# One chunk of a gated delta-rule recurrence: order of projections, Silu, key turn and state updates

### What is the reference?

```python
q = silu(conv(x @ Wq.T)); k = silu(conv(x @ Wk.T)) * DK ** -0.5; v = silu(conv(x @ Wv.T))   # causal, 4 taps per channel
a = sigmoid(x @ Wa.T + ba); beta = sigmoid(x @ Wb.T + bb)
def step(S, ins):                       # S: (b, h, 64, 128), scanned over 512 steps
    q_t, k_t, v_t, a_t, b_t = ins
    read = einsum('bhk,bhkv->bhv', k_t, S)
    err = read - v_t
    S = a_t[:, :, None, :] * S - b_t[:, :, None, None] * k_t[..., None] * err[:, :, None, :]
    o_t = einsum('bhk,bhkv->bhv', q_t, S)
    return (S, o_t)
```

### What was edited?

In each chunk, ACT's part of the second projection slot is put ahead of the first Silu group. The turn of the next chunk's keys, PE's and ACT's, goes from ahead of the second turn of W to behind the third cross product. The two filling matmuls are taken out. The updates of state tiles 0 to 3, in two pairs before with other work between them, are issued together, so `upd_done` counts 2 per chunk and not 3.

```diff
--- before.py
+++ after.py
@@ -411,7 +411,7 @@
 
             @block.tensor
             def _(pe):
-                init((pe, proj_done, NT), (pe, gq_done, 4), (pe, turned_w, 8), (pe, x_done, 3), (pe, upd_done, 3),
+                init((pe, proj_done, NT), (pe, gq_done, 4), (pe, turned_w, 8), (pe, x_done, 3), (pe, upd_done, 2),
                      (pe, xs_done, 2),  (pe, spread_done, 3), (pe, gram_done, 1), (pe, kt_done, 2))
 
         def pe_project(pe, at, slot):
@@ -450,7 +450,7 @@
             for half in range(2):
                 if j == 0:
                     pe.wait_ge(xs_used, at.n(2, 1))
-                elif j == 1:
+                elif j == 3:
                     pe.wait_ge(kt_copied, at.next().n(2, half + 1))
                 else:
                     pe.wait_ge(w_copied, at.n(8, 2 * (j - 1) + half + 1))
@@ -528,7 +528,7 @@
             nxt = at.next()
             pe.wait_ge(bd_ready, nxt.n(1, 1))
             for half in range(2):
-                pe.wait_ge(w_copied, at.n(8, half + 1))
+                pe.wait_ge(w_copied, at.n(8, 5 + half))
                 for i in range(4):
                     g = 4 * half + i
                     mm = pe.transpose(T_PS[half][:, i * P:(i + 1) * P],
@@ -565,10 +565,6 @@
                                    start=False, stop=True, skip_group_check=True)
             mm.then_inc(upd_done, 1)
 
-        def pe_fill(pe, count):
-            for i in range(count):
-                pe.matmul(T_PS[0][:, :], id_sb[:, :], w_q[:, 0, :], start=True, stop=True)
-
         def pe_chunk(pe, at):
             nxt, nwin = at.next(), at.next_window()
             slot = 3 * at.m
@@ -580,7 +576,6 @@
             pe_project(pe, nwin, slot + 1)
             pe.wait_ge(c_copied, at.n(4, 3))
             pe_gq(pe, at, 3)
-            pe_k_rows(pe, at)
             pe_turn_w(pe, at, 1)
             pe_cross(pe, at, 2)
             pe_project(pe, nwin, slot + 2)
@@ -593,18 +588,17 @@
             pe_cross(pe, at, 3)
             pe.wait_ge(c_copied, nxt.n(4, 1))
             pe_gq(pe, nxt, 1)
+            pe_k_rows(pe, at)
             pe.wait_ge(conv_done, nwin.w(NCONV, GROUP_AT[4 * at.m + 3]))
             pe.wait_ge(o_copied, at.n(4, 3))
             pe_spread(pe, at, (0, 1, 4))
             pe.wait_ge(c_copied, nxt.n(4, 2))
             pe_spread(pe, at, (2, 3))
-            pe_fill(pe, 2)
             pe_turn_w(pe, at, 3)
-            pe_update(pe, at, (0, 1))
+            pe_update(pe, at, (0, 1, 2, 3))
             pe.wait_ge(w_copied, at.n(8, 8))
             pe.wait_ge(o_copied, at.n(4, 4))
             pe_spread(pe, at, (5, 6, 7))
-            pe_update(pe, at, (2, 3))
             pe_state_read(pe, at, 0)
             pe_update(pe, at, (4, 5, 6, 7))
             pe_state_read(pe, at, 1)
@@ -688,7 +682,7 @@
 
         def act_state(act, at, f):
             r, b4 = divmod(f, 4)
-            act.wait_ge(upd_done, at.n(3, (1, 1, 2, 2, 3, 3)[f]))
+            act.wait_ge(upd_done, at.n(2, 1 + f // 4))
             s = S[:, 16 * r:16 * r + 16, :].rearrange("p (g b) v -> p g b v", b=4)[:, :, b4, :]
             nc.scalar.activation(s, S_PS[f].rearrange("p (g v) -> p g v", g=4), ACT.Copy).then_inc(s_act, 1)
 
@@ -707,7 +701,7 @@
         def act_k_rows(act, at, first=False):
             nxt = at.next()
             if not first:
-                act.wait_ge(upd_done, at.n(3, 3, back=1))
+                act.wait_ge(upd_done, at.n(2, 2, back=1))
             for half in range(2):
                 act.wait_ge(kt_done, nxt.n(2, half + 1))
                 nc.scalar.activation(k_rows[:, nxt.cp, 4 * half:4 * half + 4, :],
@@ -744,10 +738,9 @@
             act_out(act, at, 0)
             act_coef(act, at, 2)
             act_block_diag(act, own, at)
+            act_project(act, nwin, slot + 1)
             act_silu(act, nwin, group)
-            act_project(act, nwin, slot + 1)
             act_coef(act, at, 3)
-            act_k_rows(act, at)
             act_w(act, at, 1)
             act_out(act, at, 1)
             act_silu(act, nwin, group + 1)
@@ -759,6 +752,7 @@
             act_out(act, at, 2)
             act_silu(act, nwin, group + 2)
             act_coef(act, nxt, 1)
+            act_k_rows(act, at)
             act_w(act, at, 3)
             act_out(act, at, 3)
             for f in range(4):
@@ -959,7 +953,7 @@
 
         def dve_state(dve, at, f):
             r, b4 = divmod(f, 4)
-            dve.wait_ge(upd_done, at.n(3, 3))
+            dve.wait_ge(upd_done, at.n(2, 2))
             s = S[:, 16 * r:16 * r + 16, :].rearrange("p (g b) v -> p g b v", b=4)[:, :, b4, :]
             dve.tensor_copy(s, S_PS[f].rearrange("p (g v) -> p g v", g=4)).then_inc(s_dve, 1)
 
```

### What did one profiled run look like?

One profiled execution on the slowest core, in us unless ns is written; L12 is line 12 of the kernel. 1 busy time (PEld: TensorE's weight loads), 2 busy tenths in 40 slices (PEclk: granted clock), 3 DMA queues, 4 the chain that ended last, 5 costly groups with the idle time before them and its releaser, 6 DMA issues. The chain is left out here.

```text
span 4103.2 us, 73286 instructions
## 1 busy us (share of the span) xinstructions
PE 3361.2 (82%) x25494; PEld 2229.3 (54%) x25494; DVE 2482.1 (60%) x4659; ACT 1820.0 (44%) x3924; POOL 1751.8 (43%) x1911
## 2 busy tenths in 40 slices
PE   4788888888888888869987888989786887878887
PEld 2566666666666666658873435453543535334353
DVE  4677777777777777765556455453635536264452
ACT  3555555555555555544444334342523415143241
POOL 1666666666666666632224132240503214042230
PEclk8899999999999999989998998999998999989898
DMA  5011011111111011123223010100002000000000
GB/s 164 19 30 30 30 30 30 30 30 30 30 30 30 30 30 30 30 94 102 102 92 73 1 22 1 22 1 11 1 6 83 1 32 1 6 27 1 22 1 16
DMA packets 127510, 138.28 MB, mean 34 GB/s; under 512 B 76929, under 2 KB 106769, under 8 KB 120593
## 3 DMA queue, kind: packets, MB, share of 16 engines
q1 hardware_dynamic: 127120, 133.29, 10.6%
HBM read 92.10 MB, written 41.17 MB: 32 GB/s over the span
## 5 line engine op out<-in xcount | busy, mean ns | idle before, releaser
L1583 PE MATMUL f_mm<-f_wqkv,f_X 128*128 128x512 f32 x768 | 365.4, 622 | 95.3 <-ACT f_qk_all L1802 44.9
L1686 PE MATMUL f_mm<-f_cen,f_w 128*128 128x512 f32 x768 | 348.4, 613 | 34.8 <-ACT f_cen L1867 22.4
L1951 POOL TENSOR_TENSOR f_PR<-f_PR,f_rinv 128x1024 f32<-128x1024 f32 (+1 forms) x128 | 215.2, 1681 | 305.5 <-DVE f_rinv L2037 304.3
L902 DVE SCALAR_TENSOR_TENSOR r_conv<-r_p,r_cw,r_conv 128x256 f32<-128x256 f32 x612 | 287.1, 482 | 79.5 <-ACT r_conv L645 64.8
L1583 PEld LDWEIGHTS f_mm<-f_wqkv,f_X 128*128 128x128 f32 x768 | 143.6, 197 | 284.0 <-issue 190.4
L1927 POOL TENSOR_TENSOR f_qk_all<-f_qk_all,f_sqr_rot 128x1024 f32<-128x1024 f32 x64 | 150.4, 2351 | 338.9 <-DVE f_sqr_rot L1993 338.9
L1844 ACT ACTIVATE f_PR<-f_sim,f_nmax 128x256 f32<-128x256 f32 (+1 forms) x512 | 222.2, 446 | 143.8 <-DVE f_nmax L2019 126.9
L1686 PEld LDWEIGHTS f_mm<-f_cen,f_w 128*128 128x128 f32 x768 | 149.5, 196 | 235.1 <-issue 195.8
L1942 POOL TENSOR_TENSOR f_X<-f_x_next,f_X 128x1024 f32<-128x1024 f32 x16 | 30.3, 1897 | 542.0 <-SPq L1744 308.0
L2019 DVE TENSOR_REDUCE f_nmax<-f_sim 128x4 f32<-128x1024 f32 (+1 forms) x128 | 139.6, 1091 | 162.0 <-PE f_sim L1613 157.9
L2092 DVE SCALAR_TENSOR_TENSOR f_hid<-f_mm,f_b,f_gel 128x512 f32<-128x512 f32 x96 | 72.1, 751 | 270.4 <-PE f_mm L1686 240.6
(11 more groups left out here) (232 smaller groups left out, 8705.6 us busy)
## 6 DMA issues: line engine op xcount, KB each, us to landing
g_o_in<-o_d SPq DMA_DIRECT2D x18, 1024.0 KB, 5.5
r_bt<-beta_d SPq DMA_DIRECT2D x17, 1024.0 KB, 7.0
o_d<-r_V SPq DMA_DIRECT2D x16, 1024.0 KB, 4.6
r_btk<-betak_d SPq DMA_DIRECT2D x34, 256.0 KB, 4.8
r_xn_w<-xn_d SPq DMA_DIRECT2D x18, 256.0 KB, 5.8
g_xn_in<-xn_d SPq DMA_DIRECT2D x18, 256.0 KB, 2.8
x_d<-g_x SPq DMA_DIRECT2D x17, 256.0 KB, 3.3
xf_d<-g_xf SPq DMA_DIRECT2D x17, 256.0 KB, 2.0
```

Of the source, the lines that this page charges most:

```text
L902: ins = dve.scalar_tensor_tensor(out=conv[:, s, :, :], in0=src[:, :, tap:tap + WT], scalar=c_w[:, cc, tap:tap + 1], in1=conv[:, s, :, :], ...
L1583: m = pe.matmul(b.ps[:, :], X[:, u, k, off:off + P], w_qkv[:, k, kind * INNER:(kind + 1) * INNER], start=(k == 0), stop=(k == KC - 1))
L1686: m = pe.matmul(b.ps[:, :], w_1[:, k, col:col + P], cen[:, u, k, :], start=(k == 0), stop=(k == KC - 1))
L1951: pool.tensor_tensor(pr, pr, ri, ALU.mult).then_inc(s["scaled"], 1)
```

### How long did it take before?

| | |
|---|---|
| median of 3 runs | 4099.57 us (4092.46 to 4099.87) |
| the profiled execution | 4105.03 us, span 4103.2 us |
| busy PE, DVE, ACT, POOL in the span | 3361.2, 2482.1, 1820.0, 1751.8 us |
| mean granted clock of PE in the span | 0.924 |
| busy PE, DVE, ACT, POOL in 1500 to 1575 us, in the recurrence | 64.58, 60.42, 40.98, 53.43 of 75 us |
| DVE's multiply of the cross product (L936) waits for PE, 150 to 1650 us | 126.9 us in 66 waits, longest 4.5 us |

### What did the forecast say?

A chain crossing engines in each of 32 chunks was taken as the bound. Terms 2.0 + 1.5 + 2.0 - 1.5 gave about 4.0 us, cut to 3.0; 32 x 3.0 is 96 us: 4004 us, range 3955 to 4055.

### Faster or slower?

The kernel now needs 1.0% less time.

The changed kernel takes 4052.72 us (median of 6 runs, 4042.68 to 4065.24), against 4096.01 us of the kernel before in 6 runs beside it. The ratio is 0.9899 with a 95% interval of 0.9881 to 0.9917: faster by 1.0%, about 43 us. Forecast were 4004 us, some 95 us less than before. The direction was right, the size was less than half, and the time lies just inside the stated range.

What follows compares the result with a forecast made beforehand.

Steps and rivals of the forecast that it cites:

- table load and Silu off PE's way: Ahead of PE's projections: removing ACT's table load (1.28 us) and Silu (0.72 us) gains 2.0 us a chunk.
- PE keeps its full speed: Behind PE's closed gap: about 1 us less in the third projection, about 0.5 us in the matmuls behind it.
- key turn off the way: Between DVE's result and the cross product: moving eight key transposes away gains 1.97 us, taken as 2.0 us a chunk.
- DVE's convolutions: In the stretch of the gains: DVE's own convolutions let through 3 to 4 of about 4.0 us; 3.0 us taken.
- the 1.5 us that Silu's new place was to cost: On ACT: table load and Silu now precede the coefficient and W copies, giving back about 1.5 us a chunk.
- Four updates at once: State updates issued together in each chunk: counted as no gain.
- The way to the other side: Ahead of W's last turn, without filling: clock halves, 4 us lost and 3 won each chunk, 4130 us; slower 0.08.

### Why was the prediction right in direction and wrong in size?

The main cause of the outcome: moving the turn of the next chunk's keys, which stood on the way from DVE's second W to its third group, is the whole gain. Alone, with the order of Silu, the filling and the updates as before, it gives 4050.4 us against 4096.9 us beside it, 1.45 us for each of 32 chunks. The changed kernel takes 4052.7 us.

The prediction added up, per chunk, 2.0 us (table load and Silu off PE's way), 1.5 us (PE keeps its full speed) and 2.0 us (key turn off the way), took off 1.5 us because Silu now stood ahead of the copy of W, and cut the 4.0 us to 3.0 us for DVE's convolutions. The step that failed is the 1.5 us that Silu's new place was to cost; it cost about 3.1 us. With the old order of Silu put back into the changed kernel the time was 4051.5 us, the same. Between these two kernels the new order makes PE's turn of W end 3.0 us sooner behind DVE's W (5.06 to 2.04 us; forecast were 2.0 + 1.5). Of this 2.0 us are lost again ahead of the third group, 0.74 us in the next stretch and 0.66 us at the end of the chunk, less 0.28 us won at its start. So the new order was to give 2.0 us a chunk and gave nothing. Two things were missed:

- The wait in the new place. Until DVE has the cross product, ACT must do the projections' copies, the coefficients and the copy of W, and Silu with its table load was still ahead of the last two. PE idled 2.0 us ahead of the cross product, in every chunk. Waits of the cross products for ACT's copies rose from 18.0 to 74.1 us between 150 and 1600 us. With Silu put behind the copy of W instead, where ACT waits for PE anyway, the kernel took 3971.6 us, and the stretch from the second W to the third group fell from 6.40 to 4.94 us. The idea behind the term was sound, the place was one step too early.
- Full speed was not kept; the slow time moved. The prediction saw that PE ran at half speed behind its 2.77 us gap and closed this gap, and did not ask what a new gap behind Silu would do. The next stretch grew from 3.61 to 4.36 us: in one chunk the twelve matmuls of the third projection slot took 5.66 us, not 3.32 us. Both kernels without the 2.0 us gap, the one with Silu ahead of the projections and the one with Silu behind the copy, have 3.62 us there. One filling matmul in the gap brought it to 3.97 us. From DVE's second W to its fourth group PE stood at the lower clock level for 3.5 us a chunk before, 2.6 us after, and not at all with Silu behind the copy; from the fourth W to the next chunk it was 3.1, 4.6 and 3.9 us. PE's mean granted clock between 150 and 1600 us was 0.94 before, 0.92 after, and 0.96 with Silu behind the copy.

The Trainium skill, page "TensorE: Matmul & The Clock Gate", section "HAM oscillation — how this bites in real kernels", tells of a loop in which a wait for a transfer between bursts of matmuls throttles the clock again in every pass. The changed kernel's trace agrees in kind, though the wait is for ACT's copy and not every pass is hit: the wait recurs in each chunk, and the stretch behind it is long (over 4.0 us) in 20 of 32 chunks.

The other points:

- Key turn off the way, predicted at 1.97 us a chunk: right mechanism, the term was mis-sized. It measured 1.45 us alone. The 1.97 us was read at half speed, where eight such transposes take 1.09 us at full speed, and the matmuls behind the gap had been counted as a gain of their own (0.5 us); so part of it was probably counted twice.
- DVE's convolutions as a floor: not the limit in the changed kernel, where DVE still waited for PE ahead of its third group in every chunk, 1.26 us at least and 2.63 us on average. The cut from 4.0 to 3.0 us for it helped by luck. The stretch it was about gave 2.27 us. In the kernel with Silu behind the copy the floor is there: no such wait is left in 16 of 32 chunks.
- Four updates at once counted as nothing: nothing was found. The changed kernel with Silu first, without filling and with updates at once took 4051.5 us; the key turn alone, with filling and pairs, 4050.4 us. The updates were not tried by themselves.
- The way to the other side, a halved clock ahead of the last turn of W for want of filling: it happened in 9 of 32 chunks, never with the filling back, and that kernel took 4051.0 us. It was seen rightly and far from strong enough to turn the sign. It may cost more elsewhere: with the key turn back in its old place and the filling still missing, the kernel took 4151.2 us at a granted clock of 0.86.

Why the kernel with the key turn put back is so slow, the traces show in part. Its chunk is 1.6 us longer than in the kernel before. 1.2 us of this lie between DVE's second W and its fourth group, where Silu's new order makes PE wait 2.0 us ahead of the turn of W, and PE stands at the lower clock level for 6.6 us a chunk (3.5 us before). 0.5 us lie at the end of the chunk, where the filling is missing: 8.3 us at the lower level, 3.1 us before. Neither was tried alone, so their shares are read from places and not shown by runs.

What stays open: why the end of the chunk is 20.84 us in the changed kernel and 20.18 us with Silu first (4.6 and 3.7 us at the lower clock level there may explain a part), and what the filling would be worth in the fastest kernel, where the last turn of W is still slow in 10 of 32 chunks.

### What carries over to other kernels?

When work is moved off a wait, write out the receiving engine's list up to the instruction on which the chain depends next. Work put behind one such instruction but ahead of the next one has not left the chain; here one place further was worth 81 us and the place chosen nothing. Read a wait over all passes and not in one or two. Two gains read from the same stretch (shorter work, and faster work) must not be added with the work's old duration. And a gap that a change creates on PE can have a second price, in the stretch behind it: here 0.75 us a chunk.

### What did the runs show of the hardware that was not expected?

- Half speed followed a gap of 2.0 us on PE: sixteen matmuls in 2.78 us and twelve in 5.66 us, against 2.00 and 3.32 us, at a granted clock of 0.51. The length of a gap alone did not tell. The same gap was followed by half speed in 20 of 32 chunks and by full speed in 12. In the kernel before, none of the sixteen gaps of 1.5 us at the end of a chunk began a stretch at half speed; in the one with Silu behind the copy of W, 11 of 15 gaps of 1.2 us ahead of the last turn of W did.
- Single parts did not add up. Moving the key turn gave 46 us with the filling in place and Silu first; putting it back, with no filling and Silu behind the projections, cost 98 us (4151.2 against 4052.7 us).
- A switch of ACT's table cost its load and no more, where it was read: in the kernel with Silu behind the copy, the instruction ahead of the load ended at 1006.57 us, the load took 1.28 us and the first Silu began at 1007.88 us. The Trainium skill, page "ScalarE: Activation LUTs", section "What ACT_TABLE_LOAD costs", gives 1.283 us for the load, which agrees, and about 1.38 us of drain beside it, for which there is no room here.
